# Memory attention with the even and odd features of q and k in rows of their own, turned by ScalarE between partitions

### Which function is being tuned?

```python
q, k, v = split(layernorm(x) @ w_qkv)                # 16 heads of 64 features
rope(t) = t * cos + rot * sin                        # rot: (t0, t1) -> (-t1, t0) for each pair of features
for each of 32 segments of 32 positions:
    scores = rope(q_s) @ rope(k_s).T * SCALE         # causal mask within the segment
    sdpa = softmax(scores) @ v_s
    sq, sk = elu(q_s) + 1, elu(k_s) + 1              # not roped
    out = beta * (sq @ mem) / (sq @ z + 1e-6) + (1 - beta) * sdpa
    mem = mem + sk.T @ (v_s - (sk @ mem) / (sk @ z)) # mem and z go on to the next segment
    z = z + sk.sum
return out @ w_out
```

### What does the change do?

The weights of q and k are copied once into w_split, where each head's 32 even features stand ahead of its 32 odd ones, so that in the transposed q and k they lie in blocks of 32 partitions; the cosine and sine tables are loaded in the same order. The projections by w_rot go. ACT makes rot instead: for q and k each, four copies of 32 partitions x 1024 elements from raw to turned, from the even block to the odd and, with the sign changed, from the odd block to the even. DVE multiplies turned by sine in place, in SBUF. k now comes ahead of q. v is projected in one f32 product from xnT, with no high and low parts, and is filled between the additions. Two passes of the softmax (subtract the maximum, multiply by the scale) go from DVE to POOL, and scores now itself waits until the scores before have been read.

```diff
-SOFT_STEPS = 5
+SOFT_STEPS = 4
...
 def in_tiles(eng, one_tile):
...
-                         (m.cos, io["c_cos"]), (m.sin, io["c_sin"]), (m.causal, io["c_causal"])):
+                         (m.causal, io["c_causal"])):
...
-    return 16 * 7
+        for table, name in ((m.cos, "c_cos"), (m.sin, "c_sin")):
+            for r in range(2):
+                two = io[name][DH * r:DH * (r + 1)].rearrange("(i two) t -> two i t", two=2)
+                for odd in range(2):
+                    eng.dma_start(table[DH * r + SEG * odd:DH * r + SEG * (odd + 1)], two[odd]).then_inc(kept.early_in, 16)
+    return 16 * 13
...
 def memory_attention_stage(nc, K, io, kept):
...
-        w_rot = sb("w_rot", [P, 2 * INNER])
+        w_split = sb("w_split", [P, 2 * INNER])
...
-        x_high, x_low = sb("x_high", [P, P], F32R), sb("x_low", [P, P], F32R)
-        v_high, v_low = sb("v_high", [P, INNER], F32R), sb("v_low", [P, INNER], F32R)
...
+                                    "q_full q_shifted k_full k_shifted v_full scores_full q_copied k_copied v_copied rot_done cos_done "
...
-            def fill_q(f, half):
+            def fill_k(f, half):
...
-                fill(2 * half, w_qkv, 512 * half, s.q_full)
-                wait(pe, s.scores_read, f)
-                fill(2 * half + 1, w_rot, 512 * half, s.q_full)
-
-            def fill_k(f, half):
+                fill(2 * half, w_split, INNER + 512 * half, s.k_full)
+
+            def fill_q(f, half):
+                pe.wait_ge(s.k_copied, at(f, 2, half + 1))
+                fill(2 * half, w_split, 512 * half, s.q_full)
+
+            def fill_v(f, half):
+                columns = slice(2 * INNER + 512 * half, 2 * INNER + 512 * half + 512)
...
-                fill(2 * half, w_qkv, INNER + 512 * half, s.k_full)
-
-            def fill_k_turned(f, half):
-                pe.wait_ge(s.rot_done, at(f, 4, half + 1))
-                fill(2 * half + 1, w_rot, INNER + 512 * half, s.k_turned_full)
-
-            def fill_v(f):
-                wait_alone(pe, s.x_split, at(f, 2, 2), s.passed)
-                for half in range(2):
-                    columns = slice(512 * half, 512 * half + 512)
-                    pe.wait_ge(s.k_copied, at(f, 2, half + 1))
-                    nc.tensor.matmul(front_ps[2 * half][:, :], x_high[:, :], v_high[:, columns], start=True, stop=False)
-                    nc.tensor.matmul(front_ps[2 * half][:, :], x_high[:, :], v_low[:, columns], start=False, stop=False)
-                    nc.tensor.matmul(front_ps[2 * half][:, :], x_low[:, :], v_high[:, columns], start=False, stop=True).then_inc(s.v_full, 1)
+                nc.tensor.matmul(front_ps[2 * half][:, :], xnT[:, :], w_qkv[:, columns], start=True, stop=True).then_inc(s.v_full, 1)
...
             def scores(f):
+                wait(pe, s.scores_read, f)
...
-                    fill_q(w + 1, 0)
+                    fill_k(w + 1, 0)
...
+                    fill_k(w + 1, 1)
+                    fill_q(w + 1, 0)
...
-                if more:
-                    fill_k(w + 1, 0)
-                    fill_k(w + 1, 1)
...
-                    fill_k_turned(w + 1, 0)
+                    fill_v(w + 1, 0)
...
-                    fill_k_turned(w + 1, 1)
+                    fill_v(w + 1, 1)
...
-                    fill_v(w + 1)
...
+            pe.wait_ge(s.k_split, 2)
+            for half in range(2):
+                fill_k(0, half)
...
-            pe.wait_ge(s.w_turned, 4)
...
-                fill_k(0, half)
-                fill_k_turned(0, half)
-            pe.wait_ge(s.v_split, 2)
-            fill_v(0)
+                fill_v(0, half)
...
-            def split_x(f):
-                wait(act, s.v_full, at(f, 2, 0))
-                wait_alone(act, s.xnT_ready, f + 1, s.passed)
-                nc.scalar.copy(x_high[:, :], xnT[:, :]).then_inc(s.x_split, 1)
-
             def copy_front(f, k, half):
...
-                    wait(act, s.cos_done, at(f, 4, 2 * k - 2))
-                if k == 0:
-                    act.wait_ge(s.q_full, at(f, 4, 2 * half + 1))
-                else:
-                    act.wait_ge(s.k_full, at(f, 2, half + 1))
+                    wait(act, s.cos_done, at(f, 4, (0, -2)[k]))
+                act.wait_ge((s.q_full, s.k_full)[k], at(f, 2, half + 1))
...
             def front_exp(f, k):
...
+            def shift(f, k, r):
+
+                shifted = (s.q_shifted, s.k_shifted)[k]
+                if r == 0:
+                    act.wait_ge((s.q_copied, s.k_copied)[k], at(f, 2, 2))
+                    wait(act, s.rope_done, at(f, 3, (0, -1)[k]))
+                even, odd = (slice(DH * r + SEG * n, DH * r + SEG * (n + 1)) for n in range(2))
+                nc.scalar.activation(turned[k][even, :, :], raw[k][odd, :, :], ACT.Copy, scale=-1.0).then_inc(shifted, 1)
+                nc.scalar.copy(turned[k][odd, :, :], raw[k][even, :, :]).then_inc(shifted, 1)
+
             def front(f):
+                copy_front(f, 1, 0)
+                copy_front(f, 1, 1)
+                shift(f, 1, 0)
...
+                shift(f, 1, 1)
+                shift(f, 0, 0)
+                shift(f, 0, 1)
...
-                copy_front(f, 1, 0)
-                copy_front(f, 1, 1)
...
-                    split_x(w + 1)
...
-            nc.scalar.copy(v_high[:, :], w_qkv[:, 2 * INNER:3 * INNER]).then_inc(s.v_split, 1)
...
-            split_x(0)
+            for odd in range(2):
+                nc.scalar.copy(w_split[:, INNER:2 * INNER].rearrange("p (h two i) -> p h two i", two=2, i=SEG)[:, :, odd, :],
+                               w_qkv[:, INNER:2 * INNER].rearrange("p (h i two) -> p h two i", two=2, i=SEG)[:, :, odd, :]).then_inc(s.k_split, 1)
...
             def rope_sum(f, k, part, halves_done):
-                pool.wait_ge(s.cos_done, at(f, 4, 2 * k + halves_done))
-                pool.wait_ge(s.rot_done, at(f, 4, 2 * k + halves_done))
+                pool.wait_ge(s.cos_done, at(f, 4, (2, 0)[k] + halves_done))
+                pool.wait_ge(s.rot_done, at(f, 4, (2, 0)[k] + halves_done))
...
             def rope_sums(f):
-                rope_sum(f, 0, slice(0, 8), 2)
...
+                rope_sum(f, 0, slice(0, 8), 2)
+
+            def soft_shift(w):
+                pool.wait_ge(s.soft_step, at(w, SOFT_STEPS, 1))
+                nc.gpsimd.tensor_tensor(s_sb[:, :, :], s_sb[:, :, :], smax[:, :].unsqueeze(2).broadcast_to([P, HEADS, SEG]),
+                                        ALU.subtract).then_inc(s.soft_shift, 1)
+
+            def soft_scale(w):
+                pool.wait_ge(s.soft_step, at(w, SOFT_STEPS, 4))
+                nc.gpsimd.tensor_tensor(e_sb[:, :, :], e_sb[:, :, :], srec[:, :].unsqueeze(2).broadcast_to([P, HEADS, SEG]),
+                                        ALU.mult).then_inc(s.soft_scaled, 1)
...
             def tile(w):
...
+                soft_shift(w)
+                soft_scale(w)
...
-                    cosines(w + 1, 0, 0)
+                    cosines(w + 1, 1, 0)
...
+                    cosines(w + 1, 1, 1)
+                    cosines(w + 1, 0, 0)
...
-                    cosines(w + 1, 1, 0)
-                    cosines(w + 1, 1, 1)
...
-            for k in range(2):
+            for k in (1, 0):
...
             def front_rope(f, k, half):
...
-                    wait(dve, s.rope_done, at(f, 3, (-2, 0)[k]))
-                if k == 0:
-                    dve.wait_ge(s.q_full, at(f, 4, 2 * half + 2))
-                else:
-                    dve.wait_ge(s.k_turned_full, at(f, 2, half + 1))
-                nc.vector.tensor_tensor(turned[k][:, 4 * half:4 * half + 4, :], front_ps[2 * half + 1][:, :].rearrange("p (k t) -> p k t", t=P),
-                                        wide(sin).broadcast_to([P, 4, P]), ALU.mult).then_inc(s.rot_done, 1)
+                    wait(dve, s.rope_done, at(f, 3, (0, -1)[k]))
+                part = turned[k][:, 4 * half:4 * half + 4, :]
+                dve.wait_ge((s.q_shifted, s.k_shifted)[k], at(f, 4, 4))
+                nc.vector.tensor_tensor(part, part, wide(sin).broadcast_to([P, 4, P]), ALU.mult).then_inc(s.rot_done, 1)
...
             def front_phi(f, k):
...
-
-            def split_x(f):
-                wait_alone(dve, s.x_split, at(f, 2, 1), s.passed)
-                nc.vector.tensor_tensor(x_low[:, :], xnT[:, :], x_high[:, :].bitcast(F32), ALU.subtract).then_inc(s.x_split, 1)
...
             def softmax_1(w):
...
-                dve.wait_ge(s.soft_step, step(1))
-                nc.vector.tensor_tensor(s_sb[:, :, :], s_sb[:, :, :], smax[:, :].unsqueeze(2).broadcast_to([P, HEADS, SEG]),
-                                        ALU.subtract).then_inc(s.soft_shift, 1)
...
             def softmax_2(w):
...
-                dve.wait_ge(s.soft_step, step(4))
-                nc.vector.tensor_tensor(e_sb[:, :, :], e_sb[:, :, :], srec[:, :].unsqueeze(2).broadcast_to([P, HEADS, SEG]),
-                                        ALU.mult).then_inc(s.soft_step, 1)
...
```

(36 more changed lines are left out.)

### What does the profiler show before the change?

One profiled execution on the slowest core, in us unless ns is written; L12 is line 12 of the kernel. 1 busy time (PEld: TensorE's weight loads), 2 busy tenths in 40 slices (PEclk: granted clock), 3 DMA queues, 4 the chain that ended last, 5 costly groups with the idle time before them and its releaser, 6 DMA issues. The chain is left out here.

```text
span 2486.5 us, 85458 instructions
## 1 busy us (share of the span) xinstructions
PE 1982.4 (80%) x34490; PEld 1653.1 (66%) x34490; DVE 1841.4 (74%) x4410; ACT 1402.2 (56%) x2304; POOL 1092.6 (44%) x1009
## 2 busy tenths in 40 slices
PE   3779499999999999578759996674666689769994
PEld 3668388888888888467737995552222278647994
DVE  5879589999999998687765445686999955465443
ACT  1669244444444544257836453377999945646452
POOL 3757445444555444475746465355000000046463
PEclk8889699999999999688959997785555555669997
DMA  5134300000000000023251323003333230031224
GB/s 126 47 99 121 87 3 0 0 0 0 0 0 0 0 0 2 20 65 92 84 162 53 91 80 99 1 1 53 61 56 56 46 73 3 3 94 56 87 75 124
DMA packets 112884, 125.52 MB, mean 50 GB/s; under 512 B 24248, under 2 KB 94504, under 8 KB 112064
## 3 DMA queue, kind: packets, MB, share of 16 engines
q1 hardware_dynamic: 91760, 84.85, 14.2%
q0 software_dynamic: 18176, 37.79, 4.5%
q10 hardware_dynamic: 2768, 0.55, 0.2%
HBM read 60.00 MB, written 46.20 MB: 43 GB/s over the span
## 5 line engine op out<-in xcount | busy, mean ns | idle before, releaser
L2617 DVE CUSTOM_DVE_ANT_0 be_logs<-be_joint,be_logs 128x1024 f32<-128x1024 f32 x256 | 293.3, 1220 | 10.0 <-ACT be_logs L2600 8.9
L2600 ACT ACTIVATE be_logs<-be_joint,b_tiny 128x1024 f32<-128x1024 f32 x256 | 283.7, 1114 | 19.5 <-PE be_joint L2585 11.7
L2585 PE MATMUL be_joint<-be_parts_k,be_parts_q 64*128 64x512 f32 x512 | 202.3, 789 | 108.3 <-DVE be_sums L2617 91.4
L451 POOL DMA_INDIRECT d_pairs<-s_y_tile,s_x_tiles x156 | 178.7, 1145 | 126.9 <-DVE s_y_tile L1426 102.4
L2585 PEld LDWEIGHTS be_joint<-be_parts_k,be_parts_q 64*128 64x128 f32 x512 | 73.7, 285 | 236.8 <-DVE be_sums L2617 216.5
L1789 POOL TENSOR_TENSOR m_roped_q<-m_raw_q,kg_xn 128x512 f32<-128x512 f32 x64 | 82.2, 1285 | 327.7 <-ACT m_raw_q L1711 327.7
L451 POOL DMA_INDIRECT d_pairs<-g_y_tile,g_x_tiles x156 | 150.2, 963 | 80.0 <-ACT g_y_tile L901 50.4
L1426 DVE TENSOR_SCALAR s_y_tile<-s_ps_y,s_x_tiles 128x128 f32<-128x128 f32 x156 | 47.6, 347 | 147.8 <-PE s_ps_y L1260 147.8
L1260 PE MATMUL s_ps_y<-s_down,s_a_tile 128*128 x1248 | 151.7, 275 | 0.0
L1260 PEld LDWEIGHTS s_ps_y<-s_down,s_a_tile 128*128 128x128 f32 x1248 | 145.9, 192 | 0.0
L1540 PE MATMUL m_front<-m_xnT,m_w_rot 128*128 128x128 f32 x1024 | 143.4, 284 | 3.2 <-DVE m_turned_q L1845 3.2
(11 more groups left out here) (504 smaller groups left out, 6209.4 us busy)
## 6 DMA issues: line engine op xcount, KB each, us to landing
g_x_tiles<-d_rows SPq DMA_DIRECT2D x78, 132.0 KB, 2.2
s_x_tiles<-d_rows SPq DMA_DIRECT2D x78, 132.0 KB, 2.2
bw_v<-b_v SPq DMA_DIRECT2D x64, 68.0 KB, 2.1
d_rows<-d_rows SPq DMA_DIRECT2D x32, 132.0 KB
s_down<-L_ffn_We SPq DMA_DIRECT2D x16, 256.0 KB, 5.4
be_parts_q<-be_high_q SPq DMA_DIRECT2D x64, 64.0 KB, 2.3
be_parts_q<-b_soft_q SPq DMA_DIRECT2D x64, 64.0 KB, 2.3
be_parts_k<-be_high_k SPq DMA_DIRECT2D x60, 64.0 KB, 2.3
```

The source lines that it names most:

```text
L451: nc.gpsimd.indirect_dma_start(out=pairs[:, :], out_offset=bass.IndirectOffsetOnAxis(ap=x_tile[i % LOADS_AHEAD][:, h, D:D + 1].bitcast(U32 ...
L2585: last = nc.tensor.matmul(joint_ps[k % DEPTH][:, a, :], parts[b % 2][0][rows, i * P:(i + 1) * P], parts[b % 2][1][rows, half * 512:(half + ...
L2600: nc.scalar.activation(logs[k % DEPTH][:, :, :], joint_ps[k % DEPTH][:, :, :], ACT.Ln, bias=A.tiny[:, :]).then_inc(s.log_ready, 1)
L2617: nc.vector.tensor_tensor_reduce(out=flat, in0=joint_ps[k % DEPTH][:, :, :].rearrange("p a j -> p (a j)"), in1=flat, scale=1.0, scalar=0.0 ...
```

### How fast was the old version?

| | |
|---|---|
| time, median of 3 executions | 2484.35 us (2482.11 to 2486.4) |
| the profiled execution, its own time | 2488.49 us |
| its span in the profile | 2486.5 us |
| busy in the whole span | PE 1982.4, DVE 1841.4, ACT 1402.2, POOL 1092.6 us |
| first and last copy of raw q (memory attention) | start at 274.6 and at 975.9 us |

### Faster or slower?

Change in run time: +4.8%.

The changed kernel takes 2606.45 us (median of 9, 2597.06 to 2616.94) against 2486.02 us for the kernel before (median of 10): 1.0482 times as long, 95% interval 1.0461 to 1.0502. The whole difference lies in the memory attention. From the first to the last exp of raw q, 31 trips, it is 692.0 us before (287.1 to 979.1) and 814.5 after (291.7 to 1106.2): 22.3 us a trip become 26.3.

What follows compares the result with a forecast made beforehand. The prediction took ACT's row of work and waits to bound the trip: 18.5 + 5.5 = 24.0 us, 2.0 more than before; times 31 trips, 62 us more, so 2546 us, range 2450 to 2610.

Steps and rivals of the forecast that it cites:

- Both busy engines were relieved, and it did not help: Memory-attention trip of about 22 us, filled by PE and DVE: PE loses 4.3 us, DVE 2.2, yet the trip lengthens.
- ACT's work, 18.5 us a trip: ACT in each trip: eight copies of 1024 elements at 1.06 us add 8.5, from some 10.6 to some 18.5 us.
- ACT's waits, 5.5 us a trip, 24.0 in all: ACT idle for transposed x, the subtraction, transposed phi and second half of k: 5.5 us; with 18.5 work, 24.0 a trip.
- The strongest case against: Rival for the trip: waits overlap down to 2.2 us, DVE's loss allows 20.7 us, kernel about 2444; faster had 0.25.
- now from SBUF: Rope in each trip: the four products with sine stay on DVE and read from SBUF; no size given.
- The subtraction on POOL: Softmax in each trip: the subtraction takes some 1.28 us on POOL before ACT's exp; one of the waits in 5.5 us.

### Why the direction was right and the loss twice as large as forecast

**Main cause.** The kernel went from 2486 to 2606 us, and the 31 trips of the memory attention from 692.0 to 814.5. The loss has two parts. The larger: ACT's eight copies, 8.4 us a trip, stand in a row in the loop that closes a trip (copy of k, turned rows, sine product, sum, scores, projection, next x, recall, next k). With PE's clock held up by idle matmuls, and DVE's sine product reading zeros in PSUM so that POOL's sum does not slow it, cutting the copies from 1.05 to 0.62 us took 31 trips from 772.0 to 691.7 us. The smaller: PE's clock. Idle matmuls that did no work of the kernel took 2606 us to 2566 and 31 trips to 770.4. So of the 122 us that 31 trips lost, 44 come back with the clock alone, and the other 78 when the copies are halved as well, with the sine operand in PSUM. Behind the copies a second limit is hidden: a DVE product with two operands in SBUF and a POOL instruction that run at the same time slow each other. With the copies halved and the clock held up, 31 trips took 737.6 us with that operand in SBUF and 691.7 with it in PSUM.

**Both busy engines were relieved, and it did not help: right.** DVE fell from 187 to 139 us in 200, PE from 189 to 148. Part of that is only the longer trip: per trip DVE went from 20.8 to 18.3 us (2.2 less was forecast) and PE from 21.1 to 19.5, at a lower clock (4.3 less was forecast). In the kernel before these two filled the trip; afterwards none does, and the trip is set by a chain of waits through all engines.

**ACT's work, 18.5 us a trip: right.** The forecast took eight copies of 32 partitions at the 1.06 us of a relu on 128, and they took 1.04 to 1.06. The trace has 141.0 us in 200, which at 26.3 us a trip is 18.5. That the sum is met so exactly is in part luck: the terms that it names, 10.6 and 8.5, are 19.1, or 18.8 without a copy of x that goes (0.31), and the rest was not worked out.

**ACT's waits, 5.5 us a trip, 24.0 in all: mis-sized.** They came to 7.8 (26.3 less 18.5): 3.3 for the transposed x, 2.9 for k, 1.0 for the transposed phi, 0.1 for the subtraction, the rest in small gaps. This is the step that failed, and the measured time came out near the upper end of the range of 2450 to 2610 us. The forecast named the wait for x, but it gave no price to what PE does ahead of it, the scores and the output projection (1.29 and 2.05 us before), and said nothing of how PE's clock would change. With its work gone PE waits 2.2 us before the answers and some 3 us before the scores; behind the first of these waits the granted clock falls to 0.50, and the projection takes 3.7 us in the trip shown, 3.4 on average. This part of PE's work is on the loop, since the next x is turned behind it. With the clock kept up the trip went from 26.3 to 24.9 us, and the wait for x from 3.3 us (56.4 us in 17) to 1.7 (31.6 in 19). So 1.4 of the 2.3 us a trip that the forecast was short are the clock; the other 0.9 are waits of 6.1 us instead of 5.5 and work of 18.7 instead of 18.5.

The Trainium skill, "TensorE: Matmul & The Clock Gate", Part 1, says that PE's clock is halved unless activity releases it. The traces here agree: 0.50 after the waits, 1.00 where PE is kept fed.

**The strongest case against (waits overlap down to 2.2 us, 20.7 us a trip): did not happen.** ACT's waits came to 7.8 us, and to 6.1 with PE's clock kept up. Not even the kernel without any copies came there: its trip took 24.1 us. Up to 1.0 us of that may be PE's clock, which stood at 0.95. Another reason is one that the forecast left out when it said that the sine products stay on DVE, "now from SBUF": a DVE product with two operands in SBUF and a POOL instruction slow each other; one of the two sine products of q took 1.75 us there. In the changed kernel as it is this is hidden for the sine products, since the copies make that of q so late that POOL is idle (0.69 us; with the clock kept up, moving the operand to PSUM changed 31 trips from 770.4 us to 772.0). As soon as the copies get shorter it shows: halved at full clock, with the operand in SBUF, they gave back only 33 us of 80, because the sine product of q grew from 0.69 to 1.22 us on average and the sum of q from 2.36 to 3.46.

The Trainium skill, "GPSIMD Engine Reference", section Specifications, lists GpSimd's SBUF interfaces as shared with VectorE, with contention where VectorE has two SBUF inputs. The two runs with halved copies and idle matmuls that differ in nothing but this operand agree: 737.6 us with it in SBUF against 691.7 in PSUM.

**The subtraction on POOL, some 1.28 us and one of ACT's four waits: hardly a wait.** It took 1.05 us, and ACT waited 2.0 us for it in 17 trips (26.3 us in 19 trips with PE's clock kept up). With both softmax passes back on DVE the kernel took 2642 us, 36 more: there the multiplication, 0.69 us, stands ahead of the second held, for which PE, and behind it the copy of k, wait. ACT's wait for k grew by 0.7 us a trip and the projection, at a lower clock, by 0.4; on POOL the 1.05 us run beside that chain.

What stays open: without copies the kernel was tried with the sine operand in SBUF alone, so how far the trip would fall with neither is not known. With halved copies, the operand in PSUM and the idle matmuls, PE was busy 194 of 200 us, so PE may have ended the gain there. k ahead of q, v in one product and the added wait of the scores were not tried alone; all three were in the kernel that came back to 691.7 us.

### What carries over to other kernels?

Work taken from the two busiest engines is a gain only if the chain that closes the loop does not get longer: add up the loop through all engines, with the new instructions in it, before looking at busy shares. On ACT a copy of 32 partitions took as long here (1.055 us) as a relu of 128 of the same length (1.060), so a copy between partitions in four pieces is four full copies. And where PE loses work, look at what it does behind the new waits: if that is on the loop, price it at the lower clock.

### What did the runs show of the hardware?

- PE's granted clock stood at 1.00 from 400 to 950 us of the kernel before. In the trip shown of the changed one (0.82 on average from 500 to 700 us) it fell to 0.50 behind PE's wait of 2.2 us for mem and stayed there through the wait of 3.0 us for the sum of q; scores and projection ran at it (1.54 and 3.7 us for 1.29 and 2.05). Work that was of no use to the kernel, put into these waits, made it 40 us faster.
- A product of DVE with two operands in SBUF took 0.69 us alone and 1.75 us when it met a POOL instruction of 128 x 512; with one operand in PSUM it took 0.68 us beside the same instruction. POOL's side grew too, from 1.28 to 1.69 us on average for 512 elements, beside that product.
- Two costs can hide each other: at full clock, halving ACT's copies gave 33 us in 31 trips, moving the sine operand to PSUM nothing (770.4 to 772.0), and both together 79.
